# Flamingo block on eight cores: transfers reordered, value sums paired in one bank, maxima placed in the ring of transposed scores

### Which function is being tuned?

```python
def attention(q, k, v, gamma):            # q = layernorm(x), k = v = ctx: (64, 64, 256)
    qh, kh, vh = (a.reshape(64, 8, 8, 256) for a in (q, k, v))
    qk = einsum('bhdq,bhdl->bhql', qh, kh) / sqrt(8)
    return gamma * einsum('bhql,bhdl->bhdq', softmax(qk), vh).reshape(64, 64, 256)

x = x + tanh(g_xattn[0]) * attention(layernorm(x), ctx, ctx, gamma)
t = layernorm(x).reshape(-1, 256)
logits = t @ gate_w.T                     # 32 experts, the best 8 of a token are kept
w = softmax over those 8, 0 for the others
h = silu(einsum('th,eih->tei', t, w_gate)) * einsum('th,eih->tei', t, w_up)    # i = 96
x = x + tanh(g_ffn[0]) * einsum('tei,ehi->th', h * w[:, :, None], w_down)
```

### Which lines change?

Five things change together.

1. In the queue of SyncE the weights of chunk 1 and chunk 2 and the values of tile 2 are issued after the stacking transfers of tile 2; the stacking transfers of tile 3 are issued before the values of tile 3 and the weights of chunk 3 and later ones. Inside a stack, the low keys come after the high queries. The order of the small operations ahead of the loop on ScalarE, GpSimd and VectorE changes as well.
2. The value sums of two steps accumulate in one bank: the odd step takes its 32 value columns shifted by 16, so that its results fall on other rows. One copy and two transposes serve a pair, where there were two copies and four transposes.
3. The turned maxima take a place in the ring of three banks of the transposed scores; that ring has five places a step where it had four, and its waits change.
4. The value sums move to bank 6, the turned results stay in bank 7; the router's logits go to bank 7, and their products move in the order.
5. Fewer `keep_awake` products, and none in step 1.

```diff
@@ -34,7 +34,8 @@
 
 BANKS = 3
 SCORE_RING = 2
-SUM_RING = 4
+SUM_RING = 2
+SHIFT = VW // 2
 WEIGHT_RING = 8
 STAGE_RING = 8
 GU_RING = 3
@@ -46,7 +47,7 @@
 
 TURNED = (2, 3, 0, 1)
-AWAKE = (20, 12, 4, 7, 3)
+AWAKE = (20, 12, 4, 6, 2)
 
 def f32(ap):
@@ -99,7 +100,7 @@
         qm = sb("qm", [P, SCORE_RING, L], F32R)
         pr = sb("pr", [P, SCORE_RING, JOBS, KT, L])
         summed = sb("summed", [P, SUM_RING, L])
-        rec = sb("rec", [P, KT, 2, JOBS])
+        rec = sb("rec", [P, KT, JOBS, 2])
         on = sb("on", [P, 2, KT, P])
 
         x1 = sb("x1", [P, TILES, L])
@@ -138,11 +139,13 @@
 
         bank = [ctx.enter_context(nc.psum_tensor(f"bank{i}", [P, TOKENS], F32)) for i in range(8)]
         s_ps = [bank[i][:].rearrange("p (a k) -> p a k", a=KT) for i in range(BANKS)]
-        st_ps = [bank[BANKS + i][:].rearrange("p (a q) -> p a q", a=KT) for i in range(BANKS)]
-        mt_ps, rt_ps = bank[6][:, 0:L], bank[6][:, L:2 * L].rearrange("p (t h e) -> p t h e", t=TILES, h=2)
-        wt_ps = bank[6][:, 0:L]
-        pv_ps, turn_ps = bank[7][:, 0:L], bank[7][:].rearrange("p (a i c) -> p a i c", a=KT, i=2)
-        o_ps = turn_ps.rearrange("p a i (j d) -> p a i j d", d=VW)
+
+
+        ring_ps = [bank[BANKS + i][:] for i in range(BANKS)]
+        pv_ps = wt_ps = bank[6][:, 0:L]
+        rt_ps = bank[7][:, L:2 * L].rearrange("p (t h e) -> p t h e", t=TILES, h=2)
+        turn_ps = bank[7][:, 0:L].rearrange("p (a c) -> p a c", a=KT)
+        o_ps = bank[7][:, 0:L].rearrange("p (a j i d) -> p a j i d", a=KT, j=JOBS, i=2)
         at_ps = bank[7][:, 0:L]
         tp_ps = [bank[7][:, 0:L]] * 2 + [bank[2][:, 0:L], bank[7][:, 0:L]]
         g_ps = [bank[2 * i][:] for i in range(GU_RING)]
@@ -252,6 +255,13 @@
             t, rest = divmod(it - delay, GROUPS)
             return t if rest == 0 and 0 <= t < TILES else None
 
+        def scores_at(s, p):
+
+            return ring_ps[(5 * s + 1 + p + p // 2) % BANKS].rearrange("p (a q) -> p a q", a=KT)
+
+        def maxima_at(s):
+            return ring_ps[(5 * s - 2) % BANKS][:, 0:L]
+
 
         UNITS, PARTS = 2 * HALVES, HALVES + CHUNKS
@@ -280,7 +290,7 @@
         DEVIATIONS = [(0, 1), (1, 2), (2, 4), (4, 5), (5, 7)]
         OFFSETS = [(2, 4), (4, 5)]
 
-        ATTENDED, TURNED_TOKENS, ROUTED = 6, 8, 9
+        ATTENDED, TURNED_TOKENS, ROUTED = 6, 8, 10
         FIRST = -AHEAD
         PAIRS = STEPS // 2
         NOW, NEXT = slice(0, 2), slice(2, 4)
@@ -309,21 +319,20 @@
             def keys_in(t):
                 sp.dma_start(knat[:, t - 1], k_stack[t - 1, 0::SLOTS_D]).then_inc(k_in[t], 16)
 
-            def stack_queries(t):
+            def stack(t):
+
+                sp.wait_ge(ks_ones, t)
+                sp.wait_ge(k_hi_done[t - 1], 1)
+                sp.dma_start(slot(ks, 0, t), part_rows(k_hi, t)).then_inc(k_stacked[t], 16)
+                sp.dma_start(slot(ks, 1, t), part_rows(k_hi, t)).then_inc(k_stacked[t], 16)
                 sp.wait_ge(qs_zero[t - 1], 1)
                 sp.wait_ge(q_hi_done[t - 1], 1)
                 sp.dma_start(slot(qs, 0, t), part_rows(q_hi, t)).then_inc(q_stacked[t], 16)
                 sp.dma_start(slot(qs, 2, t), part_rows(q_hi, t)).then_inc(q_stacked[t], 16)
+                sp.wait_ge(k_lo_done, t)
+                sp.dma_start(slot(ks, 2, t), part_rows(k_lo, t)).then_inc(k_stacked[t], 16)
                 sp.wait_ge(q_lo_done, t)
                 sp.dma_start(slot(qs, 1, t), part_rows(q_lo, t)).then_inc(q_stacked[t], 16)
-
-            def stack_keys(t):
-                sp.wait_ge(ks_ones, t)
-                sp.wait_ge(k_hi_done[t - 1], 1)
-                sp.dma_start(slot(ks, 0, t), part_rows(k_hi, t)).then_inc(k_stacked[t], 16)
-                sp.dma_start(slot(ks, 1, t), part_rows(k_hi, t)).then_inc(k_stacked[t], 16)
-                sp.wait_ge(k_lo_done, t)
-                sp.dma_start(slot(ks, 2, t), part_rows(k_lo, t)).then_inc(k_stacked[t], 16)
 
             sp.dma_start(raw[0][:, 0, :], qk_stack[0, :, 0]).then_inc(raw_q_in[0], 16)
             sp.dma_start(raw[1][:, 0, :], qk_stack[1, :, 0]).then_inc(raw_q_in[1], 16)
@@ -342,16 +351,16 @@
             tokens_in(3)
             keys_in(3)
             tokens_in(0)
-            stack_keys(1)
-            stack_queries(1)
-            for t in range(1, TILES):
-                stage(2 * t - 2)
-                stage(2 * t - 1)
-                sp.dma_start(vals[:, t], v_cols[:, t]).then_inc(vals_in[t], 16)
-                if t >= 2:
-                    stack_keys(t)
-                    stack_queries(t)
-            for c in range(2 * TILES - 2, CHUNKS):
+            stack(1)
+            stage(0)
+            sp.dma_start(vals[:, 1], v_cols[:, 1]).then_inc(vals_in[1], 16)
+            stack(2)
+            stage(1)
+            stage(2)
+            sp.dma_start(vals[:, 2], v_cols[:, 2]).then_inc(vals_in[2], 16)
+            stack(3)
+            sp.dma_start(vals[:, 3], v_cols[:, 3]).then_inc(vals_in[3], 16)
+            for c in range(3, CHUNKS):
                 stage(c)
             for t in range(0, TILES, 2):
                 sp.wait_ge(y_done, t + 1)
@@ -442,15 +451,15 @@
             deviation(0, 1)
             deviation(1, 2)
             stacked_keys(1)
+            deviation(2, 4)
+            offsets(2, 4)
             stacked_queries(1)
             pool.wait_ge(ident_zero, 1)
             pool.wait_ge(consts_in, 16)
             pool.tensor_copy(ident3[:, 1, :], ident).then_inc(ident_done, 1)
-            deviation(2, 4)
-            offsets(2, 4)
+            stacked_keys(2)
             deviation(4, 5)
             offsets(4, 5)
-            stacked_keys(2)
             stacked_queries(2)
             stacked_keys(3)
             stacked_queries(3)
@@ -513,21 +522,20 @@
                 act.wait_ge(mt_done, s + 1)
                 if s >= SCORE_RING:
                     act.wait_ge(st_ready, JOBS * (s - SCORE_RING + 1))
-                act.copy(qm[:, s % SCORE_RING, :], mt_ps).then_inc(qm_done, 1)
+                act.copy(qm[:, s % SCORE_RING, :], maxima_at(s)).then_inc(qm_done, 1)
 
             def exps(s, p):
-                n = JOBS * s + p
-                act.wait_ge(st_ready, n + 1)
+                act.wait_ge(st_ready, JOBS * s + p + 1)
                 if s >= SCORE_RING:
                     act.wait_ge(pv_ready, s - SCORE_RING + 1)
-                act.activation(pr[:, s % SCORE_RING, TURNED[p]], st_ps[n % BANKS], ACT.Exp, scale=SCALE)\
+                act.activation(pr[:, s % SCORE_RING, TURNED[p]], scores_at(s, p), ACT.Exp, scale=SCALE)\
                     .then_inc(exp_done, 1)
 
-            def results(s):
-                act.wait_ge(pv_ready, s + 1)
-                if s >= SUM_RING:
-                    act.wait_ge(turn_ready, (s - SUM_RING) // 2 + 1)
-                act.copy(summed[:, s % SUM_RING, :], pv_ps).then_inc(summed_done, 1)
+            def results(u):
+                act.wait_ge(pv_ready, 2 * u + 2)
+                if u >= SUM_RING:
+                    act.wait_ge(turn_ready, u - SUM_RING + 1)
+                act.copy(summed[:, u % SUM_RING, :], pv_ps).then_inc(summed_done, 1)
 
             def high_tokens(t):
                 act.wait_ge(xt_ready, t + 1)
@@ -571,14 +579,14 @@
             part_of_queries(0)
             part_of_keys(3)
             part_of_queries(1)
+            normalise_stacked(2)
+            part_of_queries(2)
             first_high_keys()
-            for n in range(2, GROUPS):
-                normalise_stacked(n)
-                part_of_queries(n)
-            first_natural_queries()
+            normalise_stacked(3)
+            part_of_queries(3)
             for it in range(FIRST, STEPS):
-                if attends(it - 2):
-                    results(it - 2)
+                if pair_at(it) is not None:
+                    results(pair_at(it))
                 for p in range(JOBS):
                     if attends(it):
                         exps(it, p)
@@ -589,10 +597,11 @@
                     if p == 1 and it == STEPS - 1:
                         high_tokens(TILES - 2)
                         routing_exps(0)
+                if it == -1:
+                    first_natural_queries()
                 if it == 1:
                     gates_open()
-            results(STEPS - 2)
-            results(STEPS - 1)
+            results(PAIRS - 1)
             for n in range(4):
                 silu(n)
             high_tokens(TILES - 1)
@@ -654,8 +663,8 @@
                 dve.wait_ge(rec_done, u + 1)
                 if t >= 2:
                     dve.wait_ge(at_ready, t - 1)
-                dve.tensor_tensor(on[:, t % 2].rearrange("p a (j d i) -> p a i j d", i=GROUPS, d=DH)[:, :, steps],
-                                  o_ps[:, :, :, :, 0:DH], rec[:].unsqueeze(4).broadcast_to([P, KT, 2, JOBS, DH]),
+                dve.tensor_tensor(on[:, t % 2].rearrange("p a (j d i) -> p a j i d", i=GROUPS, d=DH)[:, :, :, steps],
```

(62 more changed lines are left out.)

### What did one profiled run look like?

The page is one execution under the profiler, slowest core; times in us unless marked ns, Lnnn a source line. Parts: engine busy times, 40 slices in busy tenths (PEclk is TensorE's granted clock), DMA queues, the critical chain, the costliest instruction groups (busy, mean ns, idle before and its releaser), DMA issues. The chain is left out here.

```text
span 180.7 us, 3692 instructions; the slowest of 8 cores (174.7 to 180.7 us)
## 1 busy us (share of the span) xinstructions
PE 169.1 (94%) x1352; PEld 138.3 (77%) x1352; DVE 137.9 (76%) x245; ACT 100.1 (55%) x197; POOL 83.3 (46%) x87
## 2 busy tenths in 40 slices
PE   7899999679899899899989999999999999999992
PEld 7777665355565666799989888888888888888891
DVE  5598899656899888377886678888888888884453
ACT  3548799646988978647355444544444445443210
POOL 5579999919607807010003545445555555440000
PEclk9999999956999999999999999999999999999999
DMA  4981699999510220200000332334300000000003
GB/s 76 272 220 67 142 226 293 375 326 359 163 76 0 87 91 11 82 0 2 4 0 0 99 103 82 111 73 133 103 0 0 0 0 5 2 0 0 4 0 116
DMA packets 10354, 16.73 MB, mean 93 GB/s; under 512 B 1504, under 2 KB 6880, under 8 KB 10336
## 3 DMA queue, kind: packets, MB, share of 16 engines
q1 hardware_dynamic: 9616, 15.97, 30.1%
q10 hardware_dynamic: 720, 0.53, 0.9%
HBM read 13.60 MB, written 0.52 MB: 78 GB/s over the span
## 5 line engine op out<-in xcount | busy, mean ns | idle before, releaser
L433 POOL TENSOR_TENSOR w_lo<-ws,w_hi 128x768 fp32r<-128x768 f32 x24 | 48.6, 2026 | 50.0 <-ACT w_hi L544 49.3
L645 DVE TENSOR_REDUCE mt<-bank 128x2 fp32r<-128x512 f32 x64 | 41.0, 681 | 7.9 <-PE bank L864 7.5
L968 PE MATMUL bank<-xh,w_hi 128*128 128x512 f32 (+1 forms) x120 | 42.6, 355 | 0.0
L968 PE MATMUL bank<-xl,w_hi 128*128 128x512 f32 (+1 forms) x120 | 41.9, 349 | 0.0
L968 PE MATMUL bank<-xh,w_lo 128*128 128x512 f32 (+1 forms) x120 | 41.7, 348 | 0.0
L523 ACT ACTIVATE pr<-bank 128x512 f32<-128x512 f32 x64 | 35.1, 598 | 7.3 <-PE bank L876 6.7
L768 DVE TENSOR_TENSOR hf<-su,wb 128x512 f32<-128x512 f32 (+1 forms) x30 | 38.8, 1295 | 0.1
L554 ACT ACTIVATE sl<-bank 128x512 f32<-128x512 f32 (+1 forms) x30 | 15.2, 512 | 40.6 <-PE bank L968 40.5
L760 DVE TENSOR_TENSOR su<-sl,bank 128x512 f32<-128x512 f32 (+1 forms) x30 | 17.2, 578 | 18.0 <-issue 9.1
L1008 PE MATMUL bank<-w_hi,ks 128*128 128x256 f32 x96 | 27.0, 281 | 0.7 <-DVE qs L752 0.7
L1008 PE MATMUL bank<-w_lo,ks 128*128 128x256 f32 x96 | 26.9, 281 | 0.0
(11 more groups left out here) (97 smaller groups left out, 221.7 us busy)
## 6 DMA issues: line engine op xcount, KB each, us to landing
ws<-in_w_all SPq DMA_DIRECT2D x24, 384.0 KB, 3.4
vals<-in_v_cols SPq DMA_DIRECT2D x3, 512.0 KB, 9.5
ks<-k_hi SPq DMA_DIRECT2D x6, 128.0 KB, 5.5
qs<-q_hi SPq DMA_DIRECT2D x6, 128.0 KB, 4.2
su<-in_qk_stack SPq DMA_DIRECT2D x4, 128.0 KB, 5.2
xin<-in_x_rows SPq DMA_DIRECT2D x4, 128.0 KB, 4.8
knat<-in_k_stack SPq DMA_DIRECT2D x3, 128.0 KB, 4.8
vals<-in_v_cols SPq DMA_DIRECT2D x1, 384.0 KB, 6.1
```

What stands on the lines that cost most here:

```text
L433: pool.tensor_tensor(w_lo[:, c % WEIGHT_RING, :], ws[:, c % STAGE_RING, :], f32(w_hi[:, c % WEIGHT_RING, :]), ALU.subtract).then_inc(w_lo_ ...
L645: dve.tensor_reduce(mt2[:, s % SCORE_RING, :, row], s_ps[(JOBS * s + j) % BANKS], AX_X, ALU.max, negate=True).then_inc(max_done, 1)
L968: last = pe.matmul(ps, w[:, r, col], x[:, k, tokens], start=(k == 0 and w is w_hi and x is xh), stop=(k == KT - 1 and w is w_lo))
```

### How long did it take before?

| | |
|---|---|
| Time, median of 3 runs | 183.32 us (182.32 to 183.75) |
| The profiled execution | 182.57 us |
| Its span on the slowest core (core 1) | 180.7 us |
| Spans of all cores | 174.7 to 180.7 us |
| TensorE busy | 169.1 us, 94% |
| VectorE busy | 137.9 us, 76% |
| ScalarE busy | 100.1 us, 55% |
| GpSimd busy | 83.3 us, 46% |
| DMA, page of the profile | 16.73 MB, mean 93 GB/s |

### What did the forecast say?

In the attention steps TensorE, VectorE and ScalarE were taken to alternate with little slack, one transfer wait setting the slowest cores apart. 183.3 - 4.5 - 1.0 - 0.5 + 1.5 = 178.8 us, with 175.8 to 182.2 us for 8 times in 10.

### Faster or slower?

The kernel now needs 1.1% less time.

The changed kernel took 181.59 us (median of 20 runs, 178.59 to 185.01), the kernel before 182.63 us (20 runs, 181.34 to 184.06). The ratio is 0.9887, with a 95% interval of 0.9847 to 0.9927: faster by 1.1%. The medians of all executions lie closer, at 0.994, so the gain is small by either measure.

What follows compares the result with a forecast made beforehand.

Steps and rivals of the forecast that it cites:

- the order of the transfers: Attention steps, stacked low queries of tile 2: issued some 5 us earlier, TensorE's wait vanishes; slowest core gains about 4.5 us.
- the clock holds: TensorE's granted clock, 0.68 in the stretch of the wait on core 1, was expected to hold once that wait vanished.
- the fewer products of zeros: Fewer `keep_awake` products on TensorE, counted together with earlier routing: a gain of perhaps 0.5 us.
- The ring: Fourth transposed score waits for its step's second exponential: 0.1 us or so in each of 14 steps, about 1.5 us lost.
- The paired value sums: Eight pairs: two of four transposes saved, about 0.3 of 0.66 us each, and eight ScalarE copies; only about 1 us counted.
- The strongest way to be slower: Attention steps: full 0.35 us wait every step (5 us), new gaps lower the clock: 185.5 us; slower by over 1%: 0.06.

### Why was the prediction right in direction and range, and too hopeful by 2.8 us?

The prediction was 178.8 us, with a range of 175.8 to 182.2 us, and faster by more than 1% as the likeliest case. The time was 181.59 us, faster by 1.1%. That it lies in the range is in part luck: the prediction started from 183.3 us, the median of three executions, and the kernel before took 182.63 us over twenty. It forecast a gain of 4.5 us, and the gain was 1.0 us by the medians of all executions and about 2 us by the ratio.

**The main cause of the gain** is the order of the transfers, as predicted. Before, TensorE sat idle for 0.9 to 2.9 us at about 35 us on seven of eight cores, since the low queries of tile 2 stood in SyncE's queue behind weights and values, and its granted clock fell to between 0.64 and 0.72 on five of them. Issued at 24.7 instead of 29.9 us they came in time on every core of the profiled execution. With that order alone the kernel took 178.04 us against 182.03 us (ratio 0.980), and with the old order put back into the changed kernel it took 182.12 us (ratio 1.001). The first of these runs shows it; the second only in part, since its slowest core had no wait for the stack and lost its clock in the opening. The prediction took 4.5 us for this term; alone it measured 4.0 us.

**The step that failed** is "the clock holds". It held at 35 us and fell in the opening, between 10 and 30 us, on one core that had met no long wait and on one whose first inputs had come late. The cause is a part that the prediction booked as a gain of 0.5 us together with earlier routing: the fewer products of zeros ahead of and inside the first steps. With the new order of the transfers, taking these products away raised the ratio from 0.980 to 0.989, about 1.7 us of 182 us; putting them back into the changed kernel brought all eight cores of the profiled execution to a clock of 0.995 or more and the time to 179.22 us. The clocks show it more plainly than the ratios, of which those of the changed kernel, 0.986 with these products and 0.989 without, have overlapping intervals. With the new order, 2 of 56 cores had a mean clock under 0.995 with these products and 45 of 96 without them; in the changed kernel it was 0 of 48 with them and 68 of 160 without. So what looked like work to be saved was holding the clock. The saving itself was real and smaller than what it cost: on undisturbed cores the stretch from the first turned maxima to the first product with `w_down` (the experts' down projection) became 0.3 us shorter without these products (74.14 to 73.84 us with the new order, 74.89 to 74.60 us in the changed kernel).

The Trainium skill, TensorE: Matmul & The Clock Gate, section "What's actually happening", says that a monitor of the engine's recent activity sets its clock to half rate or full rate. The stretches that are wholly at one level agree: 0.50 from 20 to 25 us on core 5 of the changed kernel, 1.00 on core 7. The same page lists as a remedy, in "Why this matters for your kernels", to avoid idle gaps of TensorE between bursts. The old fall at 35 us followed such a gap of 2.9 us on core 1. The length of the gap didn't decide it alone: before, core 5 waited 1.9 us and kept a clock of 1.00 from 35 to 40 us, and core 0 waited 0.9 us and fell to 0.67. The new fall on core 5 followed no listed wait above 0.4 us between 10 and 20 us, so avoiding gaps wasn't sufficient here, and the measurement decides.

**The ring** was sized rightly. The prediction said that the fourth transposed score, which must now wait for the second exponential of its own step, would cost 0.1 us a step and 1.5 us in all. The ring alone made the 14 steps between the second and the last turning of maxima 1.33 us longer (45.49 against 44.16 us) and the time 0.4% longer. VectorE didn't hide it, although between 45 and 60 us it was busy for 14.2 of 15 us on core 1 before.

**The paired value sums** were booked with 1.0 us. The turning of a pair fell from 0.66 to 0.44 us as TensorE's rows show it (four transposes to two), which would be 8 x 0.22 = 1.8 us if all of it counted. It didn't. The runs to compare are those that keep all products of zeros: with ring, pairs and the moved products together the 14 steps took 45.55 us (median of eight cores), and with the ring alone 45.47 and 45.49 us on two undisturbed cores, so no gain within the steps shows. The 45.33 us of the changed kernel is shorter because it leaves products of zeros out of these steps. Over the whole stretch from the first turned maxima to the first product with `w_down`, ring, pairs and moves together took 74.89 us and the ring alone 75.37 and 75.43 us: about 0.5 us came back. Of this, 0.3 us lies between the first and the second turning of maxima (2.80 against 3.08 and 3.09 us), before any pair is turned, so it belongs to the moved small operations, and 0.3 us behind the last turning (26.54 against 26.80 and 26.87 us). How much of the latter the pairs gave can't be said, since they weren't tried without the ring: their sums fill bank 6 over two steps, and the maxima have to leave it.

The strongest way to be slower, a ring that costs 0.35 us a step and new gaps that lower the clock, was half right: the ring cost 0.1 us a step, and the clock did fall, but the fewer products of zeros were enough for it without the ring. The prediction doesn't work out the 185.5 us of this case: with the 4.5 us gone, its terms give 183.3 - 1.0 - 0.5 + 5 = 186.8 us.

**The sum as the runs have it:**

| Kernel | First turned maxima to first product with `w_down`, undisturbed cores | Cores with a mean clock under 0.995 | Ratio to before |
|---|---|---|---|
| Before | 74.11 us (core 7) | 99 of 184 | 1 |
| New order alone | 74.14 us | 2 of 56 | 0.980 |
| New order, fewer products of zeros | 73.84 us | 45 of 96 | 0.989 |
| The change with all products of zeros | 74.89 us | 0 of 48 | 0.986 |
| The whole change | 74.60 us | 68 of 160 | 0.989 |

On undisturbed cores the parts add up: ring, pairs and the smaller moves together cost about 0.75 us in either setting (an undisturbed core is one without a wait for a transfer and without a low clock in these steps), and leaving out the products of zeros saves 0.3 us. The ratios show these costs less well. Ring, pairs and moves come to 0.6% with all products of zeros (with intervals that overlap) and to nothing without them, where the medians of all executions have 0.5% (0.989 to 0.994). What the ratios do show is the lost clock, which sets the slowest core. So the best of the kernels that were run is the new order by itself, at 178.04 us, though two of its seven executions took 181.39 and 185.14 us.

Open stays what decides which core loses its clock. Core 5 and core 1 of the changed kernel were equally busy from 10 to 20 us (9.46 and 9.51 of 10 us), and one fell to 0.50 while the other stayed at 1.00. Late first inputs may add to it: on core 0 ScalarE waited 3.68 us for them and TensorE 2.7 us for ScalarE's part of the queries before its clock fell to 0.67. One execution doesn't show that as a cause. Also open is why the changed kernel with the old order lost the clock of the opening on six cores, more than with the new order.

### What carries over to other kernels?

In a queue that also streams bulk data, put the small transfers that the next step needs ahead of the bulk that is needed later; here that was worth 2.0%, while the halved copies and transposes of the value sums gave, with all the smaller moves, about 0.5 us. Filler products that keep the clock up aren't just spare work: here they cost 0.3 us on an undisturbed core and leaving them out cost about 1.7 us of time. Take them away only with the granted clock of every core in view, and over many executions, since only some cores lose it in an execution and the slowest core sets the time. A ring that takes on one more user is paid for in waits, which must be set against what the freed bank brings.

### What did the runs show of the hardware that was not expected?

- The granted clock fell to 0.50 between 20 and 25 us on a core whose TensorE had been busy for 9.46 of the 10 us before and whose longest listed wait was 0.4 us. An equally busy core of the same execution kept 1.00.
- Twelve short products of zeros were enough to move the clock of many cores. Leaving them out, one fewer in each of the six halves of the three opening steps of the loop and six fewer in the next, changed the time by about 0.9% with the new order of the transfers, and brought the cores with a mean clock under 0.995 from 2 of 56 to 45 of 96. In the changed kernel the executions took 178.58 to 179.42 us with them (six of them) and 178.59 to 185.01 us without (twenty).
- A full set of DMA engines did not slow the steps by itself: at a share of 0.99 from 35 to 40 us TensorE was busy for 4.86 of 5 us, once the data that it needed had been issued early.
